# Graph kernel: two preparation stages made into one, running edge sums carried through the attention pass

**Profiler page.** One profiled execution on the slowest core, in us unless ns is written; L12 is line 12 of the kernel. 1 busy time (PEld: TensorE's weight loads), 2 busy tenths in 40 slices (PEclk: granted clock), 3 DMA queues, 4 the chain that ended last, 5 costly groups with the idle time before them and its releaser, 6 DMA issues. The chain is left out here.

```text
span 8237.1 us, 83800 instructions
## 1 busy us (share of the span) xinstructions
PE 4458.7 (54%) x22318; PEld 2844.4 (35%) x22318; DVE 4737.7 (58%) x8617; ACT 787.8 (10%) x2276; POOL 4949.0 (60%) x5013
## 2 busy tenths in 40 slices
PE   2166666666666666241001999734444444437999
PEld 2155454454444444230000544422222222222224
DVE  6699999999999999678800000123333333335554
ACT  1011111111111111010000000001111111100000
POOL 6777777777777777777775000177777777760000
PEclk9555555555555555555555999756666666658998
DMA  9633333333333333300002988433433334334332
GB/s 326 232 97 101 96 101 97 96 101 96 99 99 97 101 96 100 96 1 0 0 0 71 385 313 316 150 101 105 106 104 105 105 104 107 104 74 132 120 116 74
DMA packets 463688, 973.09 MB, mean 118 GB/s; under 512 B 161870, under 2 KB 246854, under 8 KB 443199
## 3 DMA queue, kind: packets, MB, share of 16 engines
q1 hardware_dynamic: 299184, 831.57, 28.0%
q0 software_dynamic: 160848, 118.47, 9.4%
q10 hardware_dynamic: 3496, 21.03, 0.8%
HBM read 597.56 MB, written 373.05 MB: 118 GB/s over the span
## 5 line engine op out<-in xcount | busy, mean ns | idle before, releaser
L125 POOL DMA_INDIRECT adj<-gr_value,gr_cell x1568 | 1556.9, 993 | 491.8 <-issue 481.0
L754 POOL DMA_INDIRECT ga_rows<-table,all_src x1568 | 1532.5, 977 | 491.6 <-issue 470.0
L1258 POOL DMA_INDIRECT em_rows<-table,em_index x1568 | 1479.3, 943 | 486.7 <-issue 456.3
L120 DVE TENSOR_SCALAR_CACHE_REDUCE gr_same<-gr_key,gr_query 128x784 bf16<-128x784 f32 (+31 forms) x1568 | 1186.1, 822 | 1.7 <-issue 1.3
L1343 PE MATMUL li_acc<-li_adj,li_parts 128*64 128x512 f16 (+1 forms) x5733 | 674.7, 372 | 783.0 <-DMA li_adj<-adj 761.5
L1694 DVE TENSOR_TENSOR_SCAN em_run<-em_flags,em_run,em_ps_m 128x512 f32<-128x512 bf16 x196 | 250.9, 1280 | 1336.3 <-PE em_ps_m L1675 1336.3
L1242 PE MATMUL ga_ps_r<-all_ident,ga_scaled 128*128 128x128 f32 x2352 | 582.9, 419 | 763.0 <-DVE ga_run L932 763.0
L1242 PE MATMUL em_ps_r<-all_ident,em_rows 128*128 128x128 f32 x784 | 218.6, 434 | 1116.9 <-DMA em_rows<-table,em_index 1116.9
L932 DVE TENSOR_TENSOR_SCAN ga_run<-ga_keep,ga_entry,ga_ps_r 128x512 f32<-128x512 bf16 x588 | 729.7, 1271 | 70.5 <-DVE ga_entry_d L927 38.1
L1242 PEld LDWEIGHTS ga_ps_r<-all_ident,ga_scaled 128*128 128x128 f32 x2352 | 473.1, 223 | 852.1 <-issue 835.8
L1242 PE MATMUL ga_ps_b<-all_ident,ga_run 128*128 128x128 f32 x2352 | 584.3, 398 | 300.9 <-ACT ga_back L817 300.9
(11 more groups left out here) (351 smaller groups left out, 6367.8 us busy)
## 6 DMA issues: line engine op xcount, KB each, us to landing
li_adj<-adj SPq DMA_DIRECT2D x147, 1632.0 KB, 8.9
sums_heads<-ga_back SPq DMA_DIRECT2D x196, 800.0 KB, 3.6
adj<-gr_zero SPq DMA_DIRECT2D x102, 784.0 KB, 4.7
filled<-gr_zero SPq DMA_DIRECT2D x196, 256.0 KB
em_fill<-filled SPq DMA_DIRECT2D x196, 256.0 KB, 3.5
em_flags<-flags SPq DMA_DIRECT2D x392, 128.0 KB, 3.5
sums<-em_back SPq DMA_DIRECT2D x196, 256.0 KB, 2.1
dt_adj<-adj SPq DMA_DIRECT2D x49, 896.0 KB, 4.7
```

The lines of the kernel that those rows point to most:

```text
L120: return nc.vector.tensor_scalar(self.same[:, slot, 0:upto], self.key[:, run, 0:upto], self.query[:, run, at], 0.0, ALU.is_equal, ALU.add, ...
L125: return pool.indirect_dma_start(d["adj"], bass.IndirectOffsetOnAxis(self.cell[:, run, e:e + 1], 0), self.value[:, run, e:e + 1], None)
L754: pool.indirect_dma_start(rows[:, b, u * TW:(u + 1) * TW], None, d["table0"], bass.IndirectOffsetOnAxis(m.src[:, c * U + u:c * U + u + 1], ...
L1258: pool.indirect_dma_start(rows[:, b, slot(u) * D:(slot(u) + 1) * D], None, table, bass.IndirectOffsetOnAxis(index[:, b, u:u + 1], 0)).then ...
```

**Starting point.**

- time, median of 3: 8215.89 us (8214.93 to 8238.06)
- profiled execution, its time / span: 8238.96 / 8237.1 us
- POOL, DVE, PE busy: 60%, 58%, 54% of the span
- `phase_search`, first to last DVE instruction: 1.1 to 144.7 us
- DVE waits in it: for the node logits; for the 50 gathers of edges: 14.7; 15.0 us
- `phase_dest`: SP's clearing stores, issue: 147.1 to 293.2 us
- `phase_dest`: running-sum scans on DVE: 188.7 to 201.9 us
- `phase_dest`: keys and addresses on DVE: 201.8 to 261.9 us
- `phase_dest`: 49 scatters to `filled4`, issue on POOL: 147.1 to 241.0 us
- `phase_dest`: three joins (scans, transposes, adds) on DVE: 277.7 to 306.1 us
- one head's edge terms: copies, transposes, copy back: 8.7 us
- chunk of the attention pass, near 2000 us: 15.5 us

**Reference program.**

```python
h = jnp.maximum(_layernorm(x), 0.0)
# attention block, 3 heads of 64
attr_sum = segment_sum(edge_attr, dst, N)
loop_attr = attr_sum / jnp.maximum(cnt, 1.0)[:, None]   # self loops
xs = (x @ lin_w).reshape(N, H, C)
a_src = jnp.einsum('nhc,hc->nh', xs, att_src)
a_dst = jnp.einsum('nhc,hc->nh', xs, att_dst)
a_edge = jnp.einsum('ehc,hc->eh', e, att_edge)          # e = ea @ lin_edge_w
logits = a_src[src] + a_dst[dst] + a_edge
logits = jnp.where(logits >= 0, logits, NEG_SLOPE * logits)
ex = jnp.exp(logits - segment_max(logits, dst)[dst])
alpha = ex / segment_sum(ex, dst)[dst]
out = segment_sum(alpha[:, :, None] * xs[src], dst) + gat_bias
```

**Modification.** The two stages become one, `phase_prep`, with common storage. The edge flags are computed before the edge terms; DVE no longer stops between heads for the node logits. The edge terms are transposed and scanned ahead of the use of the gathered edges. The running sums are transposed back and kept in a new tile, `edge.sum`; ACT copies a chunk's part of it into `back` in the attention pass, and `sums_heads` rows grow from 200 to 204 numbers. The store of `edge_sums` and its 49 gathers are gone; `phase_gat_out` takes the sums from the gathered rows. The load of the filled table waits for the scatters but no longer for the addresses. SP clears 52 pieces before it waits for the start rows, and 34 after.

```diff
-SW = HEADS * D + 2 * AW
+SW = HEADS * D + 3 * AW
...
-CLEARS = (34, 86, NPAD * WCOL // P // TILES // CLEAR)
+CLEARS = (52, 86, NPAD * WCOL // P // TILES // CLEAR)
...
+        self.total = s.sb("total", [P, HEADS, TILES])
+        self.sum = self.total[:, :, :].rearrange("p h t -> p t h")
...
-def phase_search(nc, m, d, edge, graph):
+def phase_prep(nc, m, d, edge, g):
...
+        logit_r = halves[0:ROWP, 1, 0:HEADS * ROWE].rearrange("p (h e) -> p h e", h=HEADS)
+        fill = halves[0:ROWP, :, :].rearrange("p i e -> p (i e)")[:, 0:ROWE * AW].rearrange("p (e w) -> p e w", w=AW)
...
+        spread = attr[0:ROWP, :, :].rearrange("p c t -> p (c t)")[:, 0:2 * ROWE].rearrange("p (i e) -> p i e", i=2)
...
+            sp.dma_start(m.src[:, :], d["src_cols"]).then_inc(src_in, 16)
             sp.wait_ge(zero_made, 1)
             sp.wait_ge(attr_in, 16)
-            clear(sp, d["filled4"][0:ROWS, :].rearrange("(p r) w -> p (r w)", p=P), graph.zero[:, :].bitcast(F32), filled_out)
-            clear_adj(sp, d, graph, 0, CLEARS[0])
-            sp.wait_ge(filled_out, 16)
+            clear(sp, d["filled4"][0:ROWS, :].rearrange("(p r) w -> p (r w)", p=P), g.zero[:, :].bitcast(F32), filled_out)
+            clear_adj(sp, d, g, 0, CLEARS[0])
+            sp.wait_ge(rows_ready, 1)
+            sp.dma_start(d["start_of"].rearrange("(p b) o -> p (b o)", b=NB), m.start_row[:, :]).then_inc(starts_out, 16)
+            clear_adj(sp, d, g, CLEARS[0], CLEARS[1])
...
+            pool.wait_ge(value_ready, 1)
+            pool.wait_ge(first_in, 16)
+            pool.wait_ge(node_out, 16)
+            pool.indirect_dma_start(entry[:, :], None, d["node4"], bass.IndirectOffsetOnAxis(first_dst[:, 0:1], 0)).then_inc(entry_in, 16)
+            pool.wait_ge(filled_out, 16)
+            pool.wait_ge(starts_ready, 1)
+            for b in range(NB):
+                pool.indirect_dma_start(d["filled4"], bass.IndirectOffsetOnAxis(m.start_pos[:, b:b + 1], 0), value[:, b, :], None).then_inc(scattered, 16)
...
+            for hd in range(HEADS):
+                act.wait_ge(head_ready, hd + 1)
+                if hd >= 1:
+                    act.wait_ge(logit_t, hd)
+                for a in range(A):
+                    nc.scalar.copy(split(logit, a), by_row(edge.logit, a, hd)).then_inc(logit_ready, 1)
+                act.wait_ge(logit_t, hd + 1)
+                if hd == 0:
+                    act.wait_ge(flags_ready, KINDS)
+                nc.scalar.copy(logit_r[:, hd, :], ps_z).then_inc(logit_taken, 1)
+            act.dma_start(whole_no(3), d["src_runs"].rearrange("(p r e) -> p r e", p=P, r=RUNS)).then_inc(edges_in, 16)
+            act.dma_start(whole_no(4), d["dst_rows"][1:1 + ROWS].rearrange("(p r e) -> p r e", p=P, r=RUNS)).then_inc(edges_in, 16)
+            for kind, flag in enumerate((keep[:, :], reset, end)):
+                act.dma_start(d["flags"][kind, :].rearrange("(p e) -> p e", p=ROWP), flag).then_inc(flags_out, 16)
+            act.wait_ge(table_out, 16)
+            for hd in range(HEADS):
+                act.wait_ge(sums_t, hd + 1)
+                for a in range(A):
+                    nc.scalar.copy(by_row(edge.sum, a, hd), split(ps_w[:, :, 0:ROWP], a)).then_inc(sums_taken, 1)
+            act.wait_ge(scattered, 16 * NB)
+            act.dma_start(fill, d["filled4"][0:ROWS, :].rearrange("(p e) w -> p e w", p=ROWP)).then_inc(fill_in, 16)
+            act.wait_ge(fill_in, 16)
             act.wait_ge(flags_out, 16 * KINDS)
...
+            def to_columns(hd):
+
+                for r in range(ROWT):
+                    last = nc.tensor.transpose(ps_w[:, r, 0:ROWP], spread[:, hd % 2, r * P:(r + 1) * P], m.ident[0:ROWP, 0:ROWP])
+                return last
+            for hd in range(HEADS):
+                pe.wait_ge(sums_ready, hd + 1)
+                if hd >= 1:
+                    pe.wait_ge(sums_taken, hd * A)
+                to_columns(hd).then_inc(sums_t, 1)
+            for hd in range(HEADS):
+                pe.wait_ge(spread_ready, hd + 1)
+                if hd == 0:
+                    pe.wait_ge(sums_taken, HEADS * A)
+                else:
+                    pe.wait_ge(joined, hd * A)
+                to_columns(hd).then_inc(spread_t, 1)
...
+            dve.wait_ge(raw_in, 48)
+            before, dst, behind = (raw[:, i, :] for i in range(3))
+            link(nc.vector.tensor_tensor(keep[:, :], before, dst, ALU.is_equal))
+            link(nc.vector.tensor_tensor(end, behind, dst, ALU.is_equal))
+            link(nc.vector.tensor_scalar(reset, keep[:, :], 1.0, BIG, ALU.subtract, ALU.mult))
+            link(nc.vector.tensor_scalar(end, end, 1.0, BIG, ALU.subtract, ALU.mult))
...
-                if hd == 1:
-                    dve.wait_ge(logits_ready, len(quads))
-                    link(nc.vector.tensor_copy(m.logit[:, :, :], ps_g[:, 0, 0:NB * WW].rearrange("p (b w) -> p b w", w=WW)))
-                    nc.vector.memset(table[:, :, D + HEADS:TW], 0.0)
-                    nc.vector.tensor_copy(table[:, :, D:D + HEADS], m.logit[:, :, 0:HEADS]).then_inc(table_ready, 1)
-            dve.wait_ge(raw_in, 64)
-            before, dst, behind = (raw[:, i, :] for i in range(3))
-            keep, reset, end = (flags[:, kind, :] for kind in range(KINDS))
-            nc.vector.tensor_tensor(keep, before, dst, ALU.is_equal).then_inc(flags_ready, 1)
-            link(nc.vector.tensor_tensor(end, behind, dst, ALU.is_equal))
-            dve.wait_ge(flags_ready, 1)
-            nc.vector.tensor_scalar(reset, keep, 1.0, BIG, ALU.subtract, ALU.mult).then_inc(flags_ready, 1)
-            nc.vector.tensor_scalar(end, end, 1.0, BIG, ALU.subtract, ALU.mult).then_inc(flags_ready, 1)
+                dve.sem_inc(head_ready, 1)
+            nc.vector.tensor_copy(table[:, :, 0:D], m.h[:, :, :])
+            nc.vector.memset(table[:, :, D + HEADS:TW], 0.0)
+            link(nc.vector.memset(value[:, :, HEADS:AW], 0.0))
+            dve.wait_ge(logits_ready, len(quads))
+            link(nc.vector.tensor_copy(m.logit[:, :, :], banks[:, 0, 0:NB * WW].rearrange("p (b w) -> p b w", w=WW)))
+            nc.vector.tensor_copy(table[:, :, D:D + HEADS], m.logit[:, :, 0:HEADS]).then_inc(table_ready, 1)
+            nc.vector.tensor_copy(value[:, :, 0:HEADS], m.logit[:, :, HEADS:WW]).then_inc(value_ready, 1)
...
+                if hd >= 2:
+                    dve.wait_ge(sums_t, hd - 1)
+                nc.vector.tensor_tensor_scan(spread[:, hd % 2, :], keep[:, :], logit_r[:, hd, :], carry[:, hd:hd + 1], ALU.mult, ALU.add).then_inc(sums_ready, 1)
+                dve.wait_ge(sums_ready, hd + 1)
...
-            link(nc.vector.tensor_scalar(pos[:, :], begin[:, 1:NB + 1], 1.0, 0.0, ALU.subtract, ALU.max))
-            link(nc.vector.tensor_copy(m.end_pos[:, :], pos[:, :]))
-            to_row(m.end_row[:, :])
             link(nc.vector.tensor_copy(pos[:, :], begin[:, 0:NB]))
             unless_none(m.start_pos[:, :])
+            dve.sem_inc(starts_ready, 1)
             to_row(m.start_row[:, :])
...
-            pool.wait_ge(stored, 16)
-            for b in range(NB):
-                pool.indirect_dma_start(m.edge_sum[:, b, :], None, d["edge_sums"], bass.IndirectOffsetOnAxis(m.end_pos[:, b:b + 1], 0)).then_inc(gathered, 16)
-            pool.wait_ge(gathered, 16 * NB)
...
-            act.wait_ge(sums_ready, HEADS)
-            act.dma_start(rows(d["edge_sums"]), sums[:, :, :]).then_inc(stored, 16)
-            act.wait_ge(scattered, 16 * NB)
-            act.wait_ge(cells_ready, 1)
-            act.dma_start(fill[:, :, :], rows(d["filled4"])).then_inc(loaded, 16)
-            act.wait_ge(loaded, 16)
...
+            dve.sem_inc(rows_ready, 1)
+            link(nc.vector.tensor_scalar(pos[:, :], begin[:, 1:NB + 1], 1.0, 0.0, ALU.subtract, ALU.max))
+            to_row(m.end_row[:, :])
...
-            nc.vector.tensor_tensor(g.cell[:, :, :], cell, low, ALU.bitwise_or).then_inc(cells_ready, 1)
-            dve.wait_ge(loaded, 16)
+            link(nc.vector.tensor_tensor(g.cell[:, :, :], cell, low, ALU.bitwise_or))
+
+            dve.wait_ge(fill_in, 16)
...
+                    nc.scalar.copy(back[:, b, :, HEADS * D + 2 * AW:HEADS * D + 2 * AW + HEADS].rearrange("p (i s) w -> p s i w", s=STREAMS),
+                                   edge.sum[:, bass.ds(c * U, U), :].rearrange("p (s i) w -> p s i w", s=STREAMS))
...
-                link(nc.vector.tensor_tensor(of(mean), m.edge_sum[:, lo:hi, 0:HEADS], bcast(of(m.inv_count), HEADS), ALU.mult))
-                link(nc.vector.tensor_tensor(of(mean), of(mean), bcast(of(m.has), HEADS), ALU.mult))
-                link(nc.vector.tensor_tensor(of(own), m.logit[:, lo:hi, 0:HEADS], of(mean), ALU.add))
-                link(nc.vector.tensor_tensor(of(own), of(own), m.logit[:, lo:hi, HEADS:WW], ALU.add))
-                link(nc.vector.scalar_tensor_tensor(falls[2], of(own), SLOPE, of(own), ALU.mult, ALU.max))
```

(126 more changed lines are left out.)

191 lines of the change are left out of this document (38 added, 153 removed).

**Estimate beforehand.** GpSimd's scatters and 49 gathers were taken to bound the second preparation stage; without the gathers a VectorE chain remains. 38 us saved, less 1 to 2 in the output stage, net 36: from 8215.9 to 8180 us, range 8164 to 8198.

**Outcome.** Run time stayed within half a per cent, down by 0.37%.

| | before | after |
|---|---|---|
| median of 9 runs (range), us | 8241.24 (8214.93 to 8243.73) | 8203.17 (8198.88 to 8208.02) |
| ratio, 95% interval | | 0.9963 [0.9951, 0.9975] |
| profiled execution, its span, us | 8238.96, 8237.1 | 8208.02, 8206.2 |

The kernel is faster, by about 0.4%, and ends above the range that was given. Upper group against upper group the saving is 8242.0 - 8203.2 = 38.8 us (ratio 8203.2 / 8242.0 = 0.9953). The median of three that the prediction started from, 8215.9, had two of its three runs in the lower group.

What follows compares the result with a forecast made beforehand.

Steps and rivals of the forecast that it cites:

- SyncE's clearing stores: Preparation stage: without the 13.7 us gap between stages, these stores were to end near 281 us, just inside.
- the base of the sum: Whole kernel: the net 36 us saving was taken from a median of three runs, 8215.9 us, giving 8180 us.
- Start of the attention pass: End of preparation: the pass was to start at 294 us instead of 332.5, saving 38 us.
- the chain: Work left on VectorE in preparation: edge terms near 88 us, node values near 92, scans about 140, counting to 156.
- The last scatter: GpSimd in preparation: scatters start about 9 us later but contend less with VectorE; last at 238 us, landed at 244.
- The load: Filled table's load in preparation, after the scatters land at 244 us: takes 15.5 us as before, so 260.
- the joins: VectorE after the table's load in preparation: 28.5 us, ending at 289 us.
- the change of stage: Between preparation and attention pass: some 5 us, from 289 to 294 us.
- The gathers' own price: 49 gathers on GpSimd before the attention pass; follow-up forecasts: 21 us saved without them, 20 us lost with them put back.
- the extra copy: ScalarE in the attention pass: about 0.22 us per chunk on a mostly free engine, counted as nothing.
- The rival: Attention pass: copy delays exponentials needed by VectorE and TensorE, 43 us, ending at 8222 us, no faster; no separate chance given.
- The output stage: Output stage: three more short operations behind its gathers, about 1 us per half, giving 1 to 2 us back.

**Why the prediction was right in its mechanism and wrong in its time.**

The runs of the kernel before, and those of the kernels built from either, fall into two groups some 30 us apart. The times below are medians of the upper group, and each saving is taken against runs of the kernel before from the same set (8242.0, 8243.5 or 8243.8 us).

**The main cause.** The change saves time, 38.8 us, because 49 gathers of running sums no longer stand on POOL (GpSimd) between its scatters and the attention pass. Put back into the changed kernel as 49 unused 16-byte gathers, they took 31.0 us of it back (8235.7 against 8243.5 us for the kernel before, where the changed kernel has 8203.2 against 8242.0; good to a few us, since the six times behind 8235.7 are spread over 12). Taken out of the old kernel alone they saved 23.5 us, and 34.0 with the table's load moved ahead as well. That load alone saved nothing (8244.05 against 8243.8), since the gathers still came last. The merged stage adds the last 4.8 us, and the timelines show by what: in the old kernel with both edits SyncE's clearing stores, with their gap between the two stages, ended at 293.1 us and its next read at 294.6, behind VectorE's 291.3; in the changed kernel that read is at 273.9. No run moved these stores alone, so this last part is argued.

**The step that failed: the base of the sum.** The prediction took 36 us off 8215.9 us, the median of three runs. Those three were two at about 8215 and one at 8238, and the profiled execution had taken 8238.96. More runs showed the two groups: before, 3 of 9 at 8214.9 to 8215.9 and 6 at 8238.1 to 8243.7; after, 9 of 9 at 8198.9 to 8208.0, while two kernels that differ from it by one small edit each had one time of four at 8172.8 and 8173.8. Off the upper median, 8242.0, the same 36 us give 8206, beside 8203.2 measured. The saving was of nearly the forecast size; what failed is the number that it was taken from. The traces show where the groups part. In the three traces compared TensorE is first busy over 99% of 682 us, at a granted clock of 1.00. Behind them the only profiled execution of the lower group (the changed kernel with the 49 unused gathers) finished in 48.6 us at 0.93, and its matmul of 128x64 took 275 ns. The kernels before and after finished in 78.4 and 78.2 us at 0.53, and in these and five more profiled executions, all of the upper group, that matmul took 421 ns. The change touches nothing there. The uneven mix is also why the ratio of all runs, 0.9963, shows 0.0010 less gain than the groups do (0.9953).

**Start of the attention pass: 294 forecast, 292.6 measured.** Most terms of the chain were 3 us short: edge terms done at 90.6 instead of 88, node values 95.3 instead of 92, scans 143.7 instead of 140, first scatter at 160.3 instead of 156. The stage starts them late, with its first conversion at 8.95 us instead of 5.56. The last scatter came at 240.1 (forecast 238); the 49 were issued within 79.8 us instead of 92.4 before, so their contention with VectorE's work did shrink as expected. The load went out at 244.5 (244) but took 18.5 us until the joins could start instead of 15.5; the joins took 28.5 as forecast. So they ended 2.5 us late, at 291.5 instead of 289, and the change of stage took 1.1 us instead of the 5 allowed. That these two cancel is luck. Nor does one trace fix the start to a microsecond: with one wait more in the changed kernel, which costs no time, the pass started at 288.7. SyncE's clearing stores were to end near 281, inside, and ended at 272.4.

**The gathers' own price.** Counted at 1.25 us of issue each, the 49 gathers would be 61 us, but most of that hid behind the load and the joins. What they cost is the distance from the joins' end to the end of POOL's chain plus the change of stage behind it: the pass starts 11 to 12 us after POOL's last gather is issued (309.5 to 321.2 us). Before the runs that was put at 21 us for taking them out of the old kernel and 20 for putting them back into the changed one; 23.5 and 31.0 were measured. Taken out, the pass followed VectorE's last operation in 0.9 us where 5 had been allowed. Put back, three gathers beside VectorE's scans took over 4 us each instead of 0.94, which made the queue 10 us longer than its count.

**The attention pass: nothing expected from the extra copy, and nothing found.** ScalarE's copy takes 0.22 us in each of 196 chunks, on an engine that idles 852 of every 1000 us there. Without it the kernel took 8204.0 us, with it 8203.2 (8203.1 in a kernel timed in the same set). The rival, that it delays the exponentials and eats 43 us, has fallen: the copy costs nothing that shows. The profiled pass was still 8.9 us longer after the change (2993.3 against 2984.4 us), all of it in the gathers' durations (mean 984 against 977 ns). Four profiled executions on each side don't settle whether this is the change's doing: in the old kernel and three built from it the pass lasted 2984.4, 2988.7, 2989.6 and 2993.3 us, in the changed one and three built from it 2993.3, 2996.2, 2997.6 and 2998.8, and the longest has no copy. The means, 2989.0 and 2996.5, lie 7.5 us apart, and whether that is real stays open. The timed runs show little of it, since their upper medians differ by 38.8 us where the pass starts 39.9 earlier; the profiled pair happened to lie at opposite edges of its groups (8238.96 of 8238.1 to 8243.7, 8208.02 of 8198.9 to 8208.0).

**The wait that was taken off the load** is worth nothing in the merged stage: with it put back, the kernel took 8203.1 us against 8203.2. The addresses are ready at 227.6 us and the scatters land after 240.

**The output stage** was given 1 to 2 us for its additional operations; the trace shows the kernels still 30 us apart beyond it, as they were at the end of the attention pass, so this is at most that: the first gather there starts at 3425.0 and 3395.2 us, and the last normalising product at 3527.8 and 3497.7.

**What to carry to other kernels.**

When three times of a kernel lie 23 us apart and the forecast gain is 36, find out which of them the profiled execution belongs to before subtracting anything: a saving read from a trace belongs to the group of that trace. Price work that leaves a queue not by its issue times but by what comes last once it is gone (here the load, then the joins, then SyncE's read), and try that order with two small edits: the early load was worth 0 us with the gathers in place and 10.5 without them. A small copy on an engine that idles most of each chunk can carry data that otherwise costs a gather per tile on a queue that ends last.

**What the runs showed of the hardware that was not expected.**

**Indirect transfers issued by GpSimd take longer beside some of VectorE's work.** The gathers of 128 rows take 0.94 us each on POOL. In the changed kernel with 49 unused gathers, those beside a scan of 98x2048 with its inputs in SBUF took 4.70, 4.21 and 4.22 us, and 0.94 again once the scans were over; in the kernel before they had taken 4.88, 4.21 and 4.21 beside the same scans. In the attention pass of the changed kernel, by the timeline, the gather that starts together with a multiplication of two SBUF inputs is stretched as well, and those that start as the multiplications end, or behind them, are not:

```profile
1968.37 0.98 POOL L740 DMA_INDIRECT ga_rows<-table,all_src  x1 [0.30 <-issue]
1969.42 1.89 DVE L904 TENSOR_TENSOR ga_scaled<-ga_rows,ga_weight 128x512 f32<-128x512 f32 x3
1969.66 1.27 POOL L740 DMA_INDIRECT ga_rows<-table,all_src  x1 [0.30 <-issue]
1971.24 0.94 POOL L740 DMA_INDIRECT ga_rows<-table,all_src  x1 [0.31 <-issue]
1972.49 0.94 POOL L740 DMA_INDIRECT ga_rows<-table,all_src  x1 [0.30 <-issue]
```

The last two run beside a scan (from 1971.69, 3.83 us) that reads PSUM, and keep their 0.94. The Trainium skill, "SBUF — State Buffer", section "Who interferes with whom", says that a port pair of SBUF is shared between VectorE and GpSimd under an exclusive lock, and that a VectorE instruction with two SBUF inputs contends with a GpSimd instruction that reads SBUF; the indices of these transfers lie in SBUF. The 4.2 to 4.7 us beside scans from SBUF and the 0.94 us beside the scan from PSUM agree with that.

**One tail at two clocks.** After 682 us at 99.7% busy and a granted clock of 1.00, TensorE idles 1.8 us, runs four matmuls in 0.6 us, idles 0.4 us and then works without a break to its last matmul. Of that unbroken work, 294 matmuls run at 0.50 in the changed kernel (the level of 1.2 GHz) and at 1.00 (2.4 GHz) in the one execution of the lower group; the first row is of the former, the second of the latter:

```profile
8132.50:8195.00 62.50, 62.50 (x294) 62.50 (x294) 10.77 (x16) 0.00 (x0) 0.00 (x0) 0.50 0.00 1
8165.80:8198.70 32.90, 32.90 (x294) 32.83 (x294) 10.63 (x16) 0.00 (x0) 0.00 (x0) 1.00 0.00 1
```

The 29.6 us between them are the distance of the groups. In the changed kernel the clock falls from 1.00 to 0.50 behind the idle time, between 8131.2 and 8132.2 us, and does not rise again in 62.5 us at 100% busy; in the other execution it does not fall until the matmuls are over. The Trainium skill, "TensorE: Matmul & The Clock Gate", section "Part 1: The HAM clock gate (the "warmup" mystery)", says that the moment of a transition varies from run to run, because the clock gate's watch isn't aligned to the kernel's start. That the fall came in seven executions and stayed out in one, behind the same instructions, fits it. No run here shows what decides it, or why the changed kernel had none of its nine times in the lower group and the kernel before three of nine.
